# Edge attributes in the third edge stage, keys ahead of the normalization, two open borders and early first loads in a four-layer graph network

**Profile.** The page is one execution under the profiler, slowest core; times in us unless marked ns, Lnnn a source line. Parts: engine busy times, 40 slices in busy tenths (PEclk is TensorE's granted clock), DMA queues, the critical chain, the costliest instruction groups (busy, mean ns, idle before and its releaser), DMA issues. The chain is left out here.

```text
span 7292.4 us, 107353 instructions
## 1 busy us (share of the span) xinstructions
PE 3462.5 (47%) x18429; PEld 2591.8 (36%) x18429; DVE 4894.0 (67%) x19215; ACT 2904.3 (40%) x7124; POOL 4971.3 (68%) x4572
## 2 busy tenths in 40 slices
PE   7645356656678888830016676001885333333000
PEld 1111255546666666620015555000664222222000
DVE  7999688876778888878867776222774455555544
ACT  0366211118863333346656666000331355554222
POOL 0377578874557777777767760777887677775677
PEclk9766599988989999975558888555998555555555
DMA  7488678869973333347779998223995333333443
GB/s 296 151 294 292 180 140 144 142 113 329 346 211 92 92 92 91 92 132 199 196 240 372 374 353 268 52 52 85 346 350 197 96 102 102 101 102 83 133 135 113
DMA packets 1168583, 1327.05 MB, mean 182 GB/s; under 512 B 231275, under 2 KB 968789, under 8 KB 1157938
## 3 DMA queue, kind: packets, MB, share of 16 engines
q1 hardware_dynamic: 961680, 1002.76, 42.3%
q0 software_dynamic: 206768, 323.00, 19.0%
HBM read 706.30 MB, written 646.54 MB: 186 GB/s over the span
## 5 line engine op out<-in xcount | busy, mean ns | idle before, releaser
L1806 PE MATMUL ps<-dense,w 128*128 128x256 f32 x3136 | 731.0, 386 | 185.1 <-DVE dense L1537 158.2
L555 POOL DMA_INDIRECT t_src<-tot,sidx x392 | 622.5, 1588 | 184.8 <-issue 91.7
L1806 PEld LDWEIGHTS ps<-dense,w 128*128 128x128 f32 x3136 | 581.3, 190 | 302.9 <-DVE dense L1537 193.8
L715 POOL DMA_INDIRECT dense<-t_y,ends_i x392 | 372.9, 951 | 335.2 <-ACTq L453 216.1
L1730 PE MATMUL ps<-oneh_c,oneh_p 128*128 128x395 f16 x1568 | 459.6, 431 | 278.9 <-DVE oneh_c L890 269.8
L785 ACT ACTIVATE estd<-emv,epsc 128x2 f32<-128x2 f32 (+1 forms) x588 | 174.1, 296 | 975.7 <-DVE emv L768 975.6
L1537 DVE SCALAR_TENSOR_TENSOR dense<-xT 128x256 f32<-128x256 f32 x1568 | 543.9, 419 | 4.7 <-ACT xT L1989 3.5
L678 POOL DMA_INDIRECT t_yacc<-dense,keyg x392 | 461.4, 1177 | 121.9 <-issue 116.1
L653 POOL DMA_INDIRECT out_rows<-dense,keyi x392 | 392.1, 1000 | 183.3 <-DVE dense L1712 109.5
L715 POOL DMA_INDIRECT dense<-t_xs,typ_i x392 | 418.9, 1069 | 128.4 <-issue 117.9
L715 POOL DMA_INDIRECT dense<-t_xs,ends_i x392 | 379.0, 967 | 151.2 <-issue 129.9
(11 more groups left out here) (323 smaller groups left out, 11826.0 us busy)
## 6 DMA issues: line engine op xcount, KB each, us to landing
dense<-t_xs SPq DMA_DIRECT2D x78, 1320.0 KB
dense<-in_x SPq DMA_DIRECT2D x156, 640.0 KB
t_xs<-dense SPq DMA_DIRECT2D x98, 528.0 KB, 4.7
t_xs<-hb SPq DMA_DIRECT2D x78, 660.0 KB
t_src<-dense SPq DMA_DIRECT2D x99, 512.0 KB, 6.3
t_sum<-dense SPq DMA_DIRECT2D x98, 512.0 KB
t_src<-dense SPq DMA_DIRECT2D x78, 640.0 KB
dense<-t_src SPq DMA_DIRECT2D x78, 640.0 KB
```

The costliest lines, as they stand in the source:

```text
L555: gp.indirect_dma_start(t_src, bass.IndirectOffsetOnAxis(ap=sidx[:, p.k, c:c + 1], axis=0), tot[:, p.k, c, :], None, compute_op=ALU.add).t ...
L715: gp.indirect_dma_start(rows[:, p.k, c, :], None, table, bass.IndirectOffsetOnAxis(ap=index[:, p.q * 2 + c:p.q * 2 + c + 1], axis=0)) \
L1806: i = nc.tensor.matmul(ps[:, o:o + 2 * P], w1[:, k, :], xm[:, p.w, k, :], start=(k == 0), stop=(k == R - 1))
```

**Old kernel.**

| what | value |
|---|---|
| median of 3 runs | 7295.73 us (7288.95 to 7296.6) |
| the profiled execution | 7294.12 us, span 7292.4 us |
| busy: PE, DVE, ACT, POOL | 3462.5, 4894.0, 2904.3, 4971.3 us |
| mean granted TensorE clock | 0.738 |
| normalization; GpSimd's last gathered rows stored | until 785.9; at 825.9 us |
| first edge stage | 835.8 to 1640.9 us |
| first dense stage begins | 1640.9 us |
| encoder's first load; its last evacuation | 3740.1; 4548.4 us |
| third edge stage begins | 4551.6 us |

**Task.**

```python
h = jnp.maximum(_layernorm(x, axis=-1), 0.0)
x = x + _L0_gnn_ref(h, edge_index, L0_gnn_W, L0_gnn_b)       # degrees, sum over source, W, relu, + h
h = jnp.maximum(_layernorm(x, axis=-1), 0.0)
x = x + _L1_gnn_ref(h, L1_gnn_weight, L1_gnn_bias, edge_index, edge_type_8)  # 8 relations
h = jnp.maximum(_layernorm(x, axis=-1), 0.0)
x = x + _L2_gnn_ref(h, edge_index, ...)                      # two convolutions (128, 64), decoder
h = jnp.maximum(_layernorm(x, axis=-1), 0.0)
x = x + _L3_gnn_ref(h, edge_attr_32, L3_gnn_W_fc, L3_gnn_W_attn, src, dst)
# in the last: z = h @ W_fc.T
# e = leaky_relu(s_src[src] + edge_attr @ a_e + s_dst[dst]); softmax over the edges of a target
# sum of alpha * z[src]
```

**Patch.** The edge attributes' loads and dot products move from the first edge stage to the third, where they are cut into eight parts for pairs 2 to 9; the weight row they are multiplied with is first copied to PSUM by ScalarE. The keys move from pairs 0 and 1 of the first edge stage to VectorE's program ahead of the normalization. At the border from the normalization to the first edge stage VectorE, TensorE and ScalarE report but do not wait (`leave_phase`), and at the border from the second edge stage to the encoder none of the five waits. Six blocks of x for the first dense stage are loaded at the end of the first edge stage, each when the ring slot that it overwrites has been read; three blocks for the encoder are loaded during pairs 6, 8 and 10 of the second edge stage, whose gather ring moves to other addresses for that.

```diff
         EH = T // 4
-        eas = [dense[:, i * EH * DE:(i + 1) * EH * DE].rearrange("p (t d) -> p t d", d=DE) for i in range(4)]
-        prod = dense[:, 4 * EH * DE:5 * EH * DE].rearrange("p (t d) -> p t d", d=DE)
+        EA = RING * 4 * H2
+        eas = [dense[:, EA + i * EH * DE:EA + (i + 1) * EH * DE].rearrange("p (t d) -> p t d", d=DE) for i in range(4)]
+        prod = dense[:, EA + 4 * EH * DE:EA + 5 * EH * DE].rearrange("p (t d) -> p t d", d=DE)
+        assert EA + 5 * EH * DE <= 15 * KD
...
-        gx = dense[:, 0:RING * 2 * W2].rearrange("p (k c f) -> p k c f", k=RING, c=2)
-        scaled2 = dense[:, RING * 2 * W2:RING * 2 * (W2 + D)].rearrange("p (k c f) -> p k c f", k=RING, c=2)
+        XG = 3 * K * W2
+        gx = dense[:, XG:XG + RING * 2 * W2].rearrange("p (k c f) -> p k c f", k=RING, c=2)
+        scaled2 = dense[:, XG + RING * 2 * W2:XG + RING * 2 * (W2 + D)].rearrange("p (k c f) -> p k c f", k=RING, c=2)
+        assert XG + RING * 2 * (W2 + D) <= 12 * KD
...
+        def leave_phase(eng, who):
+
+            phases[who] += 1
+            eng.drain().then_inc(gate, 1)
...
             for q in range(4):
                 load_target_rows(Pair(0, q))
-            for i in range(4):
-                for lo, hi in ((0, 112), (112, LASTP)):
-                    sp.dma_start(eas[i][lo:hi], ea[lo * T:hi * T, :].rearrange("(p t) d -> p t d", t=T)
-                                 [:, i * EH:(i + 1) * EH, :]).then_inc(AE["ld"][i].sem, 16)
-                n = min(max(LASTN - i * EH, 0), EH)
-                if n:
-                    lo = LASTP * T + i * EH
-                    sp.dma_start(eas[i][LASTP:P, 0:n, :], ea[lo:lo + n, :].rearrange("(p t) d -> p t d", p=1)) \
-                        .then_inc(AE["ld"][i].sem, 16)
             for q in range(4, RING):
                 load_target_rows(Pair(0, q))
...
             pair_loop(sp, (rest_of_rows, 0), (clear_sums, 0))
+            for u in (4, 5, 0, 1, 2, 3):
+                sp.wait_ge(E0["mm"].sem, E0["mm"].after(NPAIR - (NPAIR - 1 - u) % RING))
+                sp.dma_start(xin0[u], rows_of(x, u, P)).then_inc(X0["load"][u].sem, 16)
             sp.wait_ge(S0["clear"].sem, S0["clear"].after(16 * NCLEAR))
             end_phase(sp, SP)
 
             def conv0_x(w, p):
+                if isinstance(w.b, int) and w.b < WIDE:
+                    return
                 if needed(w.b - WIDE + 1):
                     sp.wait_ge(L0["gain"].sem, L0["gain"].after(w.b - WIDE + 1))
...
+            def enc_ahead(p):
+                if isinstance(p.q, int) and p.q in (6, 8, 10):
+                    u = (p.q - 6) // 2
+                    rows = PT if u == 0 else P
+                    sp.dma_start(xs[u][0:rows], rows_of(t_xs, NB - u, rows)).then_inc(L2["ld"][u].sem, 16)
+            pair_loop(sp, (clear(t_yacc, zrow[:, :, 0:H2], E2["h"]), 0), (keep_runs2, 1), (enc_ahead, 0))
             sp.wait_ge(CL["zeroed"].sem, CL["zeroed"].after(32 * NCLEAR))
-            end_phase(sp, SP)
+            leave_phase(sp, SP)
 
             def enc_load(r, u, p):
                 b = r * SLOTS + u
+                if isinstance(b, int) and b < SLOTS:
+                    return
                 if needed(b - SLOTS + 1):
                     sp.wait_ge(L2["h"].sem, L2["h"].after(b - SLOTS + 1))
...
+
+            for i in range(4):
+                for lo, hi in ((0, 112), (112, LASTP)):
+                    sp.dma_start(eas[i][lo:hi], ea[lo * T:hi * T, :].rearrange("(p t) d -> p t d", t=T)
+                                 [:, i * EH:(i + 1) * EH, :]).then_inc(AE["ld"][i].sem, 16)
+                n = min(max(LASTN - i * EH, 0), EH)
+                if n:
+                    lo = LASTP * T + i * EH
+                    sp.dma_start(eas[i][LASTP:P, 0:n, :], ea[lo:lo + n, :].rearrange("(p t) d -> p t d", p=1)) \
+                        .then_inc(AE["ld"][i].sem, 16)
 
             def keep_runs3(p):
                 sp.wait_ge(R3["second"].sem, R3["second"].after(p.q + 1))
...
             gath2 = rows_pool(gp, E2, t_xs[0:N, :], src_i, gx, E2["sc"])
             pairs((gath2, 0))
             carry_pool(gp, R2, Z2, t_run2, msg[:, 0, 0, :])
-            end_phase(gp, PO)
+            leave_phase(gp, PO)
             late_pool(gp, G2, G2["written2"], t_run2, t_sum, gs2)
...
             end_phase(v, VE)
-            ln_vector(v, A0, dis[0])
-            end_phase(v, VE)
-
-            def attributes(i):
...
+            nc.vector.memset(se[:, :], 0.0)
+            nc.vector.memset(cont[:, 0:1], 0.0)
+            nc.vector.memset(keyend[:, T - 1:T], float(2 * NR))
+            nc.vector.tensor_tensor(cont[:, 1:T], dst_f[:, 1:T], dst_f[:, 0:T - 1], ALU.is_equal).then_inc(C0["made"].sem, 1)
+            v.wait_ge(C0["made"].sem, C0["made"].after(1))
+            chain(nc.vector.scalar_tensor_tensor(out=keyend[:, 0:T - 1], in0=cont[:, 1:T], scalar=float(2 * NR),
+                                                 in1=dst_f[:, 0:T - 1], op0=ALU.mult, op1=ALU.add))
+            keys_late()
+            ln_vector(v, A0, dis[0])
+            leave_phase(v, VE)
...
             def e0_between(pair):
-                if isinstance(pair.q, int) and pair.q == 0:
-                    nc.vector.memset(se[:, :], 0.0)
-                    nc.vector.memset(cont[:, 0:1], 0.0)
-                    nc.vector.memset(keyend[:, T - 1:T], float(2 * NR))
-                    nc.vector.tensor_tensor(cont[:, 1:T], dst_f[:, 1:T], dst_f[:, 0:T - 1], ALU.is_equal) \
-                        .then_inc(C0["made"].sem, 1)
-                    v.wait_ge(C0["made"].sem, C0["made"].after(1))
-                    nc.vector.scalar_tensor_tensor(out=keyend[:, 0:T - 1], in0=cont[:, 1:T], scalar=float(2 * NR),
-                                                   in1=dst_f[:, 0:T - 1], op0=ALU.mult, op1=ALU.add)
-                if isinstance(pair.q, int) and pair.q == 1:
-                    keys_late()
                 if isinstance(pair.q, int) and pair.q == 8:
                     needs()
-                if isinstance(pair.q, int) and 3 <= pair.q < 7:
-                    attributes(pair.q - 3)
             nc.vector.tensor_tensor(aside.rearrange("p (q c) -> p q c", c=4),
                                     spare.rearrange("p (a c) -> p a c", a=1).to_broadcast([P, T // 4, 4]),
...
             nc.vector.tensor_scalar(msg[:, 0, 0, :], ps[:, SUMS:SUMS + D], carried[:, 1:2], None, ALU.mult) \
                 .then_inc(Z2["total"].sem, 1)
-            end_phase(v, VE)
+            leave_phase(v, VE)
...
+            def first_attributes(i):
+                nc.vector.tensor_tensor(prod[0:LASTP], eas[i][0:LASTP], ps[0:LASTP, 0:DE].rearrange("p (a d) -> p a d", a=1)
+                                        .to_broadcast([LASTP, EH, DE]), ALU.mult).then_inc(AE["v"].sem, 1)
+                v.wait_ge(AE["v"].sem, AE["v"].after(4 * i + 1))
+                nc.vector.tensor_reduce(se[0:LASTP, i * EH:(i + 1) * EH], prod[0:LASTP], AX.X, ALU.add).then_inc(AE["v"].sem, 1)
+                v.wait_ge(AE["v"].sem, AE["v"].after(4 * i + 2))
+
+            def last_attributes(i, n):
+                nc.vector.tensor_tensor(prod[96:P, 0:n], eas[i][96:P, 0:n], ps[96:P, 0:DE]
+                                        .rearrange("p (a d) -> p a d", a=1).to_broadcast([P - 96, n, DE]), ALU.mult) \
+                    .then_inc(AE["v"].sem, 1)
+                v.wait_ge(AE["v"].sem, AE["v"].after(4 * i + 3))
+                nc.vector.tensor_reduce(se[96:P, i * EH:i * EH + n], prod[96:P, 0:n], AX.X, ALU.add) \
+                    .then_inc(AE["v"].sem, 1)
+                v.wait_ge(AE["v"].sem, AE["v"].after(4 * i + 4))
+
+            def attributes(i, part):
+
+                n = min(max(LASTN - i * EH, 0), EH)
+                if part == 0:
+                    v.wait_ge(AE["ld"][i].sem, AE["ld"][i].after(48 if n else 32))
+                    first_attributes(i)
+                elif n:
+                    last_attributes(i, n)
+
             def e3_sums(p):
+                if isinstance(p.q, int) and p.q == 2:
+                    v.wait_ge(AE["row"].sem, AE["row"].after(1))
+                if isinstance(p.q, int) and 2 <= p.q < 10:
+                    attributes((p.q - 2) // 2, p.q % 2)
                 v.wait_ge(E3["gath"][p.k].sem, E3["gath"][p.k].after(p.n * 32 + 32))
                 run_sums(v, R3, p, toty, gy[:, p.k, 0, :], gy[:, p.k, 1, :], "keep", 16)
...
             node_loop(pe, (target_count, 0))
-            end_phase(pe, PE)
+            leave_phase(pe, PE)
...
             run_close_tensor(pe, R2, Z2, tot, D, carry)
-            end_phase(pe, PE)
+            leave_phase(pe, PE)
...
             ln_scalar(a, A0)
-            end_phase(a, AC)
+            leave_phase(a, AC)
...
             pair_loop(a, (e2_root, 0), (e2_body, 1), (e2_scaled, 3))
-            end_phase(a, AC)
+            leave_phase(a, AC)
...
             end_phase(a, AC)
 
```

(10 more changed lines are left out.)

**Outcome.** Change in run time: -0.33%.

The changed kernel takes 7263.76 us (median of 5 runs, 7258.86 to 7274.18) against 7288.95 us for the kernel before (median of 5 runs, 7283.78 to 7296.6): ratio 0.9967, 95% interval 0.9955 to 0.9978. The profiled execution has a span of 7262.0 us against 7292.4.

Page of the changed kernel, part 1: busy time (share of the span) and instructions of each engine.

The account below looks back on a forecast made before the run. GpSimd was taken to limit the first and third edge stages, ScalarE the first dense stage, transfers the second. Sum: 7296 - 46 + 20 - 4 - 7 = 7259 us, range 7242 to 7277.

Parts of the forecast that it names:

- The gain in the first edge stage: First edge stage: attributes and keys no longer hold up GpSimd's scatters at the head, so it ends about 46 us earlier.
- another job of VectorE: First edge stage, pair 8: ten microseconds of another VectorE job stay and cost some 4 us.
- VectorE's own turn: First edge stage: VectorE needs about 3.2 us a pair, against 3.8 us for GpSimd's scatters.
- The loss in the third edge stage: Third edge stage: 42.7 us of attributes delay the run sums that gathers wait for; about 20 us lost.
- the sentence on the slow side: Strongest way to slower: late attribute loads cost the third edge stage 43 and 15 us, and early loads slow scatters; 7311 us.
- The early loads and open borders: Early loads bring little, in the two dense stages; open borders and keys at the head come to about zero.
- 4 us for the first dense stage: First dense stage: ScalarE is full from 1680 on, so early loads gain only at the start-up, some 4 us.
- 7 us for the encoder: Second dense stage, limited by transfers: VectorE's 15.07 us wait for block 2 falls away, the sums' gate stays; 7 us gained.
- Moving the keys ahead: Head of the first edge stage: about zero, as the first scatter still waits for the last gathered rows.

**Why the prediction was right, and the term that was too small.**

**The main cause.** The attributes' products and sums (42.7 us on VectorE) were moved from a stage in which they stood in front of GpSimd's scatters to one in which they stand in front of GpSimd's gathers. The first edge stage became 45.4 us shorter (791.47 to 746.04 us), the third 28.2 us longer (492.05 to 520.28 us), and with some 11 us from the rest of the change the kernel went from 7288.95 to 7263.76 us. That the move is behind both was measured by itself: with it alone the kernel took 7279.27 us against 7294.75, with the first edge stage at 746.86 and the third at 520.18 us; with everything but it 7283.22 us, with the two at 789.40 and 492.07 us.

**The gain in the first edge stage was sized right.** The forecast was 46 us, because GpSimd's scatters at 3.8 us a pair set the pace behind the head and only the head waited for VectorE; pair 8 was expected at 873 plus some 4 us for another job of VectorE, and came at 876.61. The 4 us came in a way that the forecast did not name: GpSimd did not wait for that job, but one scatter beside it took 5.35 us instead of 1.54. VectorE's own turn was put at 3.2 us a pair; in the kernel before it started a pair's work every 3.49 us at 1000 us, still less than GpSimd's 3.7. Nothing of the gain was lost later: the last scatter moved by 46.4 us, pair 8 by 46.7.

**The loss in the third edge stage was named, but put at 20 us instead of 28.** The reasoning was that the gather of a pair waits for the run sums of the pair six before it, so that parts of the attributes in a row, longer together than this lead, stop GpSimd, which can't catch up. That is what happened. (The forecast had pair 15 wait for pair 9; the eighth part is empty, so it was pair 14 that waited for pair 8. The same sum for that pair gives about 22 us: VectorE free at 4561 + 42.7 + 7 x 0.7 = 4608.6, less 4587.05.) With the loads left out the stage took 512.72 us, so that the parts in a row alone cost 20.7 us. The step that was too small is this term: it left out the loads that moved along, 6.4 MB at the head of the stage, which only appeared in the sentence on the slow side. (The 7311 us there are 3 us more than its priced terms give, 7296 - 46 + 43 + 15 = 7308; no row stood for these 3 us of slowed scatters.) With the loads the first run sum came 10.2 us after the first gather instead of 3.9, and the stage lost another 7.6 us. With the parts one to a turn of the ring (every sixth pair) the loss was 8.2 us, and with that and no loads 0.2 us (492.24 us). So the row of parts and the loads are all of it, and they add up; the added work as such costs nothing here.

The Trainium skill's page "DMA: Bandwidth & Descriptors", section "Issuing engines are not separate DMA queues", says that transfers started by different engines end up on the same 16 DMA engines and interleave. The trace agrees: SyncE's loads put off the first use of GpSimd's gathers by 6.3 us, with the DMA engines' share at 0.98 in the stage's first 21 us against 0.20 before, though the two are issued by different engines.

**The early loads and open borders came out about as forecast, but hardly above the noise.** The forecast was 4 us for the first dense stage and 7 us for the encoder. The second edge stage and the encoder together took 1362.0 and 1368.0 us in the two kernels without the early loads, and 1356.3 to 1363.0 us, 1358.5 in the mean, in the six kernels with them: 6 us, though the two ranges touch. Of these the second edge stage, which carries the loads, gives back some 3 us (540.1 and 540.7 us without them, 542.7 to 545.2 with them); the encoder keeps the rest. The first dense stage took 484.5 and 481.9 us without early blocks and 478.2 to 484.9 with them, so its 4 us are not resolved; ScalarE is full there once the stage runs (37.73 of 40 us). Moving the keys ahead and not waiting at the border into the first edge stage did not bring its first scatter forward, as forecast: it came 1.0 us earlier, but 1.3 us earlier in the kernel that has neither. The keys were worth 3.6 us at pair 8, which the forecast had counted in the 46.

**The sum.** Forecast 46 - 20 + 4 + 7 = 37 us, with 7259 us as the time; in the two profiled executions the terms were 45 - 28 + 6 + 6, the rest belonging to stages that nothing was changed in. The measured difference of the medians is 25 us, between 16 and 33 by the interval of the ratio (0.9955 to 0.9978). Of the missing 12 us, 8 are the third edge stage's; the rest is no more than unchanged stages differ by from one execution to the next (5 us in the relations, 9 between the third edge stage and the attention). That 7263.76 us lies only 5 us from the forecast is in part luck: the sum began at 7296 us, and beside the changed kernel the kernel before took 7288.95 us, which hid 7 of the 12.

**What to carry to other kernels.**

Work that stands in front of what reads a ring cost nothing here as long as each piece was shorter than the lead of the ring and the reader caught up before the next: seven pieces of up to 6.9 us cost 20.7 us in a row and 0.2 us one to a turn (both without their loads), with gathers at 2.5 us a pair and six pairs of lead. When work moves, its loads move along: price them in the new place by the delay of the transfers that the stage lives on, and by the stretch in which they run rather than the whole stage: here the DMA engines were nearly full for the first 21 us of a stage of 520, and the loads cost 7.6 us. And where an engine held up in a stretch sets the pace behind it, as GpSimd did in the first edge stage, the whole of the hold-up was to be had; a single pair's time, read at the end of the stretch and at the end of the stage, shows it.

**What the runs showed of the hardware.**

A transfer that GpSimd issues while VectorE works on two operands in SBUF, the main on-chip memory, was held up; with one of the operands in PSUM, the memory of the matmuls' results, it was not. In the kernel before, scatters of 1.54 us were in the company of the attributes' products:

Timeline of the kernel before, GpSimd in the first edge stage; VectorE's product ran from 868.03 to 871.45 and its reduction, with one input, from 871.48.
```profile
864.81 1.54 POOL L555 DMA_INDIRECT t_src<-tot,sidx  x1 [0.30 <-issue]
868.30 4.55 POOL L555 DMA_INDIRECT t_src<-tot,sidx  x1 [1.96 <-DVE sidx L605]
873.16 1.56 POOL L555 DMA_INDIRECT t_src<-tot,sidx  x1 [0.30 <-issue]
```
The scatter that met the product took 4.55 us, the one that met the reduction 1.56 us; two more that began during a product took 4.56 and 4.55 us. In the changed kernel the job of 4.18 us at 863.08, again with two such inputs, stretched a scatter to 5.35 us, while the gathers beside the products of the third edge stage, whose weight row lies in PSUM, stayed at 0.95 us (mean of all 954 ns). The Trainium skill's page "SBUF — State Buffer", section "Who interferes with whom", says that a VectorE instruction with two inputs in SBUF contends with a GpSimd instruction that reads SBUF, and that one with at most one such input, outside some fast modes, does not. The traces agree.

The kernel before shows both sides elsewhere, too. Timeline, VectorE and GpSimd: a gather of the normalization beside a comparison with two inputs in SBUF, then a scatter of the encoder beside a product with one input in PSUM.
```profile
339.03 0.82 DVE L886 TENSOR_TENSOR oneh_p<-iop,hpar 128x640 f16<-128x640 f16 x1
339.18 1.50 POOL L515 DMA_INDIRECT xT<-t_src,keyg  x1 [0.30 <-issue]
...
3810.87 0.82 DVE L1617 TENSOR_TENSOR dense<-ps,dz 128x640 f32<-128x640 f32 x1
3811.14 0.97 POOL L678 DMA_INDIRECT t_sum<-xT,keyg  x1 [0.31 <-issue]
```
The 29 gathers into `xT` that began during that comparison took 1.01 to 1.50 us, gathers that began during statistics with one input 0.94 to 0.98; the encoder's scatters that began during the product with PSUM took 0.97 to 1.00 us, those that began during a sum of two operands in SBUF (`dense<-dense,hb`) up to 1.79. The third edge stage with its weight row left in SBUF was not run, and what the stretched scatters cost the first edge stage was not measured apart.

The third edge stage repeats itself far better than the dense ones: without the attributes it took 492.05, 492.07 and 492.06 us in three kernels, while from its last gather to the attention's first it took 650 to 659 us in all eight kernels, which are alike there. Not every edge stage does: the first took 741.8 to 746.0 us in the five kernels without attributes and keys in it. A term of a few microseconds can be settled by one execution in the third edge stage, and not in the others.
